# Attention scores contracted over strips of 32 or 64 rows, the mask inside the strip, the loop over head groups written out

## The chip, the cores and the metric

The kernel runs on one core of a Trainium2 chip. The time is the device time of one execution in microseconds (us), here the median of three. The granted TensorE clock is given as a share of full speed: 0.50 is 1.2 GHz and 1.00 is 2.4 GHz.

## What is computed

Two layers of a small network. The first has an attention of 16 heads of 16 columns without a causal mask over 2 sequences of 1024 tokens, a mixture of experts, an attention over whole rows, and the experts again. The second has a causal attention of the same shape (`a1`), a gated network with a Hadamard transform, a causal attention of 32 heads of 8 columns in which four heads share one K and V (`b1`), and the network again. What the change touches is this part:

```python
q, k, v = heads(x @ Wq), heads(x @ Wk), heads(x @ Wv)
scores = jnp.einsum('bhqd,bhkd->bhqk', q, k) * scale
scores = jnp.where(causal, scores, -jnp.inf)       # a1 and b1 alone
attn = jax.nn.softmax(scores, axis=-1)
out = jnp.einsum('bhqk,bhkd->bhqd', attn, v)
```

Both layers work on 2 x 1024 tokens in the attentions named here: 1024 queries by 1024 keys for each head.

## The kernel before

Each phase of the network is a block of hand-ordered programs, one for each engine, tied by semaphores. The function `attention` is used three times: `a0` (head width dh = 16, not causal), `a1` (dh = 16, causal) and `b1` (dh = 8, causal, one K head for four Q heads). The profile's names begin with `a_` for a0 and a1 both, and with `b_` for b1.

**Quads.** Four heads of one sequence are a quad: 8 quads in a0 and a1, 16 in b1. Q and K of a quad lie in SBUF with their contraction rows on the partitions, the high and the low part of the numbers as separate rows: Q high, Q low, Q high against K high, K high, K low, which makes 3·dh rows (48 or 24), then two rows in which Q holds the negated maxima (high and low part) and K holds ones. The rest up to row 96 (`ROWS`) is zero in Q. All four heads are side by side in the free dimension, `Q[u]` is `[P, 4, S]`, and every score matmul contracts over 96 rows. There is a ring of three such buffers.

**Two passes.** The first pass (`scores1`, L865) computes scores for the row maxima in 512-column chunks: 64 for a quad of a0. DVE takes each chunk's maximum, with the mask where the chunk has a diagonal (`maximum`, L990 and L993). When all are there, the negated maxima are transposed on PE (`turn_maxima`, L871), split by DVE and carried by two DMAs into the two rows of Q (`maxima` of SP, L805 and L806). The second pass goes by units, one tile of 128 keys by up to 512 queries for four heads: `scores2` (L880) computes the transposed scores, now less their maxima, and in a tile that crosses the diagonal a 128-row bf16 matmul of an identity with the mask is added in the same PSUM bank (L884). ACT takes the exponential (L968), and `product` (L899) multiplies with V, for four heads at once in four column tiles of the array, shown as one row x8 with its weight loads. A quad has 16 units in a0 and 12 in a1 and b1, 8 of these 12 with a diagonal.

**The order of the work.** While the second pass of one quad runs, the chunks of the first pass of the next one are spread over its gaps by a table of columns (`gap_of`), the first of them (`early`) even one quad ahead. Scores of both passes have a ring of three PSUM banks each: PE waits at L862 for a bank that DVE has read, at L879 for one that ACT has read. Before the first quad stands a prologue with all chunks of quad 0. SP's queue issues, for each quad, the seven DMAs of the quad two ahead (L793 three for Q, L796 a copy of two zero rows of Q, L798 three for K) and the two maxima rows. PE starts a quad by waiting for the maxima rows (`m_in`).

**The loop.** `over_quads` (L775) writes the first quad out, puts three quads in the body of a `Fori` loop, and writes the rest out. In a0 and a1 the loop runs once. In b1 it runs four times, with three turns back.

Of the kernel before, what the change touches and what calls it, by code (L numbers as in the profile page):

```python
# [407 lines left out]


def qkv(nc, name, xn, weight, first, dh, q_scr, k_scr, k_rows, V, v_cols,  # L410
# [13 lines left out]
    with Phase(nc, name) as ph:  # L424
# [28 lines left out]
        with nc.Block() as block:  # L453
# [28 lines left out]
            def _(pool):  # L482
                if not rms:
                    set_constant_rows(pool, first, first_set)
                if rms:
# [133 lines left out]
def attention(nc, name, first, q_scr, k_scr, V, O, ident, masks, dh, scale, causal):  # L619
# [84 lines left out]
    with Phase(nc, name) as ph:  # L704
        Q = [first[0]] + [ph.sb(f"Q{u}", [P, 4, S], F32R) for u in range(1, R)]
        K = [first[1]] + [ph.sb(f"K{u}", [P, kh, S], F32R) for u in range(1, R)]
        VS = [ph.sb(f"VS{u}", [P, ST, kh, 32]) for u in range(R)]
# [1125 lines left out]
```

## Time and profile before

| | |
|---|---|
| median of three executions | 2921.86 us (2921.22 to 2924.17) |
| span of the profiled execution | 2922.6 us |
| quads of a0 | 200.9 to about 590 us |
| quads of a1 | 1574 to about 1850 us |
| quads of b1 | 2142.5 to 2723.6 us |
| PE busy | 2572.4 us, 88% |
| DVE busy | 1848.8 us, 63% |
| ACT busy | 1308.7 us, 45% |

The profiled execution's own time and its span are the same to within what lies around the span; the median of the timed executions is 0.7 us below the span. In the rows below a matmul's length is modelled and holds its way through the array, so that of two matmuls that follow each other the distance of their starts is the cost, and the length tells the clock: 0.63 us for 512 columns at 1.2 GHz, 0.39 us at 2.4 GHz.

### The profile page before, as it was taken

How to read it: one execution, taken by the hardware profiler on the slowest of the kernel's cores; microseconds unless marked ns; L12 is line 12 of the kernel's file. 1: busy time of each engine (PE TensorE's matmuls, PEld its weight loads, DVE VectorE, ACT ScalarE, POOL GpSimd, SP SyncE). 2: the span in 40 equal slices, each digit the busy share in tenths (PEclk: the TensorE clock that was granted, in tenths of full speed). 3: DMA queues.
4: the chain of work that ended last, by engine and by line, in shares of the span. 5: the costliest groups of instructions: out<-in, count | busy, mean ns of one | idle time of the engine just before them, and what ended most of it. 6: DMA issues, size and time to landing. Idle time of an engine off the chain costs nothing. (4 is left out here: it accounts for less than half of the span.)

```text
span 2922.6 us, 43756 instructions
## 1 busy us (share of the span) xinstructions
PE 2572.4 (88%) x14384; PEld 1762.2 (60%) x14384; DVE 1848.8 (63%) x4604; ACT 1308.7 (45%) x2492; POOL 298.8 (10%) x338
## 2 busy tenths in 40 slices
PE   4689999969997886999769999798699999999798
PEld 2445555458886775788754555587555555555587
DVE  4488888366565544755547776456577677775455
ACT  3416666733332332333222666422146556566432
POOL 2310000052001102400020000220200000000110
PEclk8769999989997997999876999799779999999799
DMA  2341311020000001100043331000301000010000
GB/s 74 129 53 23 46 23 24 1 64 18 1 0 18 1 0 35 45 1 0 14 137 47 46 48 22 25 21 9 87 16 17 16 16 15 11 19 3 29 15 29
DMA packets 54933, 87.86 MB, mean 30 GB/s; under 512 B 8752, under 2 KB 35376, under 8 KB 54704
## 3 DMA queue, kind: packets, MB, share of 16 engines
q1 hardware_dynamic: 54768, 85.87, 14.2%
q8 instruction: 78, 1.28, 0.2%
q14 instruction: 87, 0.71, 0.1%
HBM read 58.58 MB, written 25.17 MB: 29 GB/s over the span
## 5 line engine op out<-in xcount | busy, mean ns | idle before, releaser
L968 ACT ACTIVATE a_at_PR<-a_at_s 128x512 f32<-128x512 f32 (+3 forms) x896 | 444.3, 552 | 285.9 <-PE a_at_s L880 218.6
L993 DVE TENSOR_REDUCE a_at_mxp<-a_at_s 128x1 f32<-128x512 f32 x640 | 405.5, 683 | 91.1 <-PE a_at_s L865 89.8
L968 ACT ACTIVATE b_at_PR<-b_at_s 128x512 f32<-128x512 f32 (+3 forms) x768 | 353.2, 492 | 212.4 <-PE b_at_s L884 151.6
L990 DVE CUSTOM_DVE_ANT_0 b_at_junk<-b_at_s,b_at_mask 128x128 bf16<-128x128 f32 (+3 forms) x512 | 242.2, 487 | 92.5 <-PE b_at_s L865 86.4
L865 PE MATMUL a_at_s<-a_at_K,a_at_Q 96*128 96x512 f32 (+1 forms) x560 | 233.0, 434 | 1.2 <-DVE a_at_mxp L990 0.9
L899 PE MATMUL a_at_o<-a_at_PR,a_at_VS 128*32 128x512 f32 (+3 forms) x1792 | 219.0, 561 | 0.0
L993 DVE TENSOR_REDUCE b_at_mxp<-b_at_s 128x1 f32<-128x512 f32 x256 | 176.2, 688 | 61.7 <-PE b_at_s L865 42.2
L880 PE MATMUL a_at_s<-a_at_Q,a_at_K 96*128 96x512 f32 (+2 forms) x560 | 210.7, 394 | 3.9 <-ACT a_at_PR L968 3.6
L865 PE MATMUL b_at_s<-b_at_K,b_at_Q 96*128 96x512 f32 (+1 forms) x480 | 191.5, 428 | 15.5 <-DVE b_at_mxp L993 13.0
L865 PE MATMUL a_at_s<-a_K,a_Q 96*128 96x512 f32 (+1 forms) x336 | 153.3, 518 | 44.3 <-DMA a_K<-k 43.3
L220 PE MATMUL m_py<-m_e_w2hi,m_hhi 128*128 128x256 f32 x576 | 168.6, 293 | 15.3 <-issue 15.3
L220 PE MATMUL m_pg<-m_xhi,m_e_w1hi 128*128 (+1 forms) x432 | 172.3, 399 | 10.4 <-DVE m_hf L1345 8.7
L865 PEld LDWEIGHTS a_at_s<-a_at_K,a_at_Q 96*128 96x128 f32 x560 | 109.2, 199 | 115.3 <-DVE a_at_mxp L993 68.0
L880 PE MATMUL b_at_s<-b_at_Q,b_at_K 96*128 96x512 f32 (+1 forms) x480 | 173.5, 372 | 0.5 <-ACT b_at_PR L968 0.2
L220 PE MATMUL m_pg<-m_xlo,m_e_w1hi 128*128 (+1 forms) x432 | 173.0, 400 | 0.0
L220 PE MATMUL m_pg<-m_xhi,m_e_w1lo 128*128 (+1 forms) x432 | 172.9, 400 | 0.0
L899 PE MATMUL b_at_o<-b_at_PR,b_at_VS 128*32 128x512 f32 (+3 forms) x1536 | 167.9, 510 | 0.0
L220 PE MATMUL m_py<-m_e_w2hi,m_hlo 128*128 128x256 f32 x576 | 167.9, 291 | 0.0
L220 PE MATMUL m_py<-m_e_w2lo,m_hhi 128*128 128x256 f32 x576 | 167.1, 290 | 0.0
L990 DVE CUSTOM_DVE_ANT_0 a_at_junk<-a_at_s,a_at_mask 128x128 bf16<-128x128 f32 (+3 forms) x256 | 120.7, 487 | 55.5 <-PE a_at_s L865 54.3
L1335 DVE SCALAR_TENSOR_TENSOR X<-m_py,m_cw,X 128x256 f32 x288 | 119.5, 477 | 56.4 <-PE m_py L220 56.4
L865 PEld LDWEIGHTS b_at_s<-b_at_K,b_at_Q 96*128 96x128 f32 x480 | 94.0, 203 | 90.1 <-DVE b_at_mxp L993 36.6
(341 smaller groups left out, 5470.1 us busy)
## 6 DMA issues: line engine op xcount, KB each, us to landing
a_at_Q<-q SPq DMA_DIRECT2D x30, 256.0 KB
a_at_K<-k SPq DMA_DIRECT2D x30, 256.0 KB
m_e_st<-in_moe_w SPq DMA_DIRECT2D x18, 368.0 KB, 3.2
a_Q<-q SPq DMA_DIRECT2D x18, 256.0 KB
a_K<-k SPq DMA_DIRECT2D x18, 256.0 KB
m_e_st<-in_moe_w SPq DMA_DIRECT2D x18, 256.0 KB, 3.4
q<-a_p_qhi SPq DMA_DIRECT2D x16, 256.0 KB, 2.1
q<-a_p_qlo SPq DMA_DIRECT2D x16, 256.0 KB, 2.2
```

Source lines behind the costliest of these rows:

```text
L220: last = pe.matmul(out, a, b, start=start and n == 0 and m == 0, stop=stop and n == len(pairs) - 1 and m == 2)
L865: pe.matmul(s1[:, bank1(q, n), 0:wide], Q[u][0:ROWS, h, qt * P:(qt + 1) * P], K[u][0:ROWS, h % kh, kc * CH:kc * CH + wide], start=True, st ...
L880: ins = pe.matmul(s2[:, bank, first:CH], K[u][0:ROWS, h % kh, kt * P:(kt + 1) * P], Q[u][0:ROWS, h, c * CH + first:(c + 1) * CH], start=Tr ...
L899: ins = pe.matmul(o[32 * h:32 * h + 32, c, q0:CH], VS[u][:, kt, h % kh, :], PR[:, n % 4, h, q0:CH], start=kt == 0, stop=n in ends)
L968: act.activation(PR[:, n % 4, h, q0:CH], s2[:, bank2(q, n, h), q0:CH], ACT.Exp, scale=scale).then_inc(p_ready, 1)
L990: dve.tensor_tensor_reduce(junk[:, bank, 0:cols], s1[:, bank, 0:cols], mask[:, CH - cols:CH], 1.0, NEG, ALU.add, ALU.max, to).then_inc(s1_ ...
L993: dve.tensor_reduce(to, s1[:, bank, 0:cols], AX.X, ALU.max).then_inc(s1_free, 1)
L1335: ins = dve.scalar_tensor_tensor(out=x, in0=py[:, t, :], scalar=cw[:, tok, e], in1=x, op0=ALU.mult, op1=ALU.add)
```

## The change

The four heads of a quad are laid out in strips of partitions. With dh = 16 a strip has 64 rows: two strips (`NS` = 2) with two heads each (`HS` = 2). With dh = 8 a strip has 32 rows: four strips with one head each. A score matmul reads only its head's strip, and in it 3·dh rows in the first pass (48 or 24) and 3·dh + 2 in the second (50 or 26), so neighbouring matmuls stand in different row ranges of the array. In b1 the shared K head is loaded into each of the four strips. The padding to 96 rows goes, and with it the zeros and the copy of L796.

The mask is added inside the strip: an identity of 128 rows cannot stand there, so it is cut into `NS` pieces (`pick`, `veil`), each contracted over the strip's 64 or 32 rows, and all added in the same bank. One mask matmul becomes two in a1 and four in b1: 256 become 512, and 512 become 2048.

The order of heads and chunks now alternates between strips. The loads of a quad become 6·NS DMAs, 12 in a0 and a1 and 24 in b1 (one third to one quarter of the size each), the maxima rows 2·NS. `over_quads` writes every quad out.

```diff
+def strip_rows(dh):
+    return 64 if 3 * dh + 2 > 32 else 32
+def set_ones(pool, keys, done):
+    pool.memset(keys[:, :, :].bitcast(F32), 1.0).then_inc(done, 1)
...
+    STRIP = strip_rows(dh)
+    NS = P // STRIP
+    HS = 4 // NS
+    order = [s * HS + slot for slot in range(HS) for s in range(NS)]
...
-    chunks = [(h, qt, kc) for h in range(4) for qt in range(ST) for kc in range(2)
-              if not causal or kc * CH < (qt + 1) * P]
+    chunks = [(s * HS + slot, qt, kc) for slot in range(HS) for qt in range(ST) for kc in range(2)
+              for s in range(NS) if not causal or kc * CH < (qt + 1) * P]
...
+    def strip(h, rows):
+        base = h // HS * STRIP
+        return slice(base, base + rows)
...
-            quad((0, 0))
-            with eng.Fori(0, (NQ - 3) // R) as j:
-                for r in range(R):
-                    quad((j, 1 + r))
-            for n in range(1 + (NQ - 3) // R * R, NQ):
+            for n in range(NQ):
                 quad((0, n))
...
-                    sp.dma_start(f(Q[u][mrow:mrow + 2, :, :]), f(Q[u][ROWS - 2:ROWS, :, :])).then_inc(qk_in[u], 16)
...
+                    for s in range(NS):
+                        hq = slice(s * HS, (s + 1) * HS)
+                        hk = hq if kh == 4 else slice(0, 1)
+                        for part, row in ((0, 0), (1, dh), (0, 2 * dh)):
+                            at = slice(s * STRIP + row, s * STRIP + row + dh)
+                            sp.dma_start(f(Q[u][at, :, :]), q_scr[part, bass.ds(i, 1), hq].rearrange(
+                                "o h p n -> p (o h) n")).then_inc(qk_in[u], 16)
...
-                    sp.dma_start(f(Q[u][mrow:mrow + 1, :, :]), f(mhi[:, u, :])).then_inc(m_in, 16)
-                    sp.dma_start(f(Q[u][mrow + 1:mrow + 2, :, :]), f(mlo[:, u, :])).then_inc(m_in, 16)
+                    for s in range(NS):
+                        row, tiles = s * STRIP + mrow, slice(s * HS * ST, (s + 1) * HS * ST)
+                        sp.dma_start(f(Q[u][row:row + 1, :, :]), f(mhi[tiles, u, :])).then_inc(m_in, 16)
+                        sp.dma_start(f(Q[u][row + 1:row + 2, :, :]), f(mlo[tiles, u, :])).then_inc(m_in, 16)
...
-                    pe.matmul(s1[:, bank1(q, n), 0:wide], Q[u][0:ROWS, h, qt * P:(qt + 1) * P],
-                              K[u][0:ROWS, h % kh, kc * CH:kc * CH + wide], start=True, stop=True).then_inc(s1_full, 1)
+                    rows, slot = strip(h, 3 * dh), h % HS
+                    pe.matmul(s1[:, bank1(q, n), 0:wide], Q[u][rows, slot, qt * P:(qt + 1) * P],
+                              K[u][rows, slot, kc * CH:kc * CH + wide], start=True, stop=True).then_inc(s1_full, 1)
...
-                    ins = pe.matmul(s2[:, bank, first:CH], K[u][0:ROWS, h % kh, kt * P:(kt + 1) * P],
-                                    Q[u][0:ROWS, h, c * CH + first:(c + 1) * CH], start=True, stop=not diagonal(n))
+                    rows, slot = strip(order[m], mrow + 2), order[m] % HS
+                    ins = pe.matmul(s2[:, bank, first:CH], K[u][rows, slot, kt * P:(kt + 1) * P],
+                                    Q[u][rows, slot, c * CH + first:(c + 1) * CH], start=True, stop=not diagonal(n))
                     if diagonal(n):
-                        ins = pe.matmul(s2[:, bank, q0:q0 + P], ident_bf[:, :], mask_kq[:, :], start=False, stop=True)
+                        whole = strip(order[m], STRIP)
+                        for a in range(NS):
+                            ins = pe.matmul(s2[:, bank, q0:q0 + P], pick[whole, a, :], veil[whole, a, :],
+                                            start=False, stop=a == NS - 1)
```

PE's program at the start of b1's first quad, before: a scores2 of quad 0 (`b1_at_s2<-b1_Q0,b1_K0`), its mask, then a scores1 of quad 1. A fresh scores2 stands behind each.

```order
L880 MATMUL b1_at_s2<-b1_Q0,b1_K0 128x512
L884 MATMUL b1_at_s2<-b1_at_mask_kq,b1_at_ident_bf 128x128
L865 MATMUL b1_at_s1<-b1_at_K1,b1_at_Q1 128x512
L880 MATMUL b1_at_s2<-b1_Q0,b1_K0 128x512
L884 MATMUL b1_at_s2<-b1_at_mask_kq,b1_at_ident_bf 128x128
L865 MATMUL b1_at_s1<-b1_at_K1,b1_at_Q1 128x256
L880 MATMUL b1_at_s2<-b1_Q0,b1_K0 128x512
L884 MATMUL b1_at_s2<-b1_at_mask_kq,b1_at_ident_bf 128x128
L865 MATMUL b1_at_s1<-b1_at_K1,b1_at_Q1 128x512
```

The same place in the changed kernel:

```order
L903 MATMUL b1_at_s2<-b1_Q0,b1_K0 128x512
L908 MATMUL b1_at_s2<-b1_at_veil,b1_at_pick 128x128 x4
L887 MATMUL b1_at_s1<-b1_at_K1,b1_at_Q1 128x512
L903 MATMUL b1_at_s2<-b1_Q0,b1_K0 128x512
L908 MATMUL b1_at_s2<-b1_at_veil,b1_at_pick 128x128 x4
L887 MATMUL b1_at_s1<-b1_at_K1,b1_at_Q1 128x512
L903 MATMUL b1_at_s2<-b1_Q0,b1_K0 128x512
L908 MATMUL b1_at_s2<-b1_at_veil,b1_at_pick 128x128 x4
L887 MATMUL b1_at_s1<-b1_at_K1,b1_at_Q1 128x512
```

Each mask is four matmuls now. The scores around it are as wide as before, apart from the order of the chunks, and stand in the strips of different heads.

SP's queue at b1's first quads, before (two maxima rows of quad 0, then the loads of quad 2 and the rows of quad 1):

```order
L805 DMA b1_Q0<-b1_at_mhi 1x32x128
L806 DMA b1_Q0<-b1_at_mlo 1x32x128
L793 DMA b1_at_Q2<-q8 8x4x1024 x3
L796 DMA b1_at_Q2<-b1_at_Q2 2x4096
L798 DMA b1_at_K2<-k8 8x1024 x3
L805 DMA b1_at_Q1<-b1_at_mhi 1x32x128
L806 DMA b1_at_Q1<-b1_at_mlo 1x32x128
```

The same place in the changed kernel:

```order
L817 DMA b1_Q0<-b1_at_mhi 1x8x128
L818 DMA b1_Q0<-b1_at_mlo 1x8x128
L817 DMA b1_Q0<-b1_at_mhi 1x8x128
L818 DMA b1_Q0<-b1_at_mlo 1x8x128
L817 DMA b1_Q0<-b1_at_mhi 1x8x128
L818 DMA b1_Q0<-b1_at_mlo 1x8x128
L817 DMA b1_Q0<-b1_at_mhi 1x8x128
L818 DMA b1_Q0<-b1_at_mlo 1x8x128
L804 DMA b1_at_Q2<-q8 8x1024 x3
L808 DMA b1_at_K2<-k8 8x1024 x3
L804 DMA b1_at_Q2<-q8 8x1024 x3
L808 DMA b1_at_K2<-k8 8x1024 x3
```

The two maxima rows have become eight DMAs of eight tiles each, and the seven of a load 24, of which the first twelve are shown.

## Rows read from the trace of the kernel before

**Rows 1.** the page: busy us, share and instructions of each engine

```profile
PE 2572.4 (88%) x14384; PEld 1762.2 (60%) x14384; DVE 1848.8 (63%) x4604; ACT 1308.7 (45%) x2492; POOL 298.8 (10%) x338
```

**Rows 2.** windows: us; busy us and count per engine; granted clock

```profile
150.00:200.00 50.00, 43.84 (x75) 21.20 (x75) 43.64 (x75) 0.00 (x0) 7.36 (x5) 0.50 0.33 42
...
250.00:300.00 50.00, 49.91 (x267) 26.17 (x266) 42.05 (x78) 34.63 (x67) 0.61 (x1) 1.00 0.26 34
...
2200.00:2250.00 50.00, 49.53 (x339) 28.52 (x336) 39.05 (x136) 33.06 (x73) 0.24 (x1) 1.00 0.08 13
```

**Rows 3.** timeline of a unit of a0: start, us, engine, line, operation

```profile
263.10 1.07 PE L899 MATMUL a_at_o<-a_at_PR,a_at_VS 128*32 128x512 f32 x8
...
264.10 0.50 PE L865 MATMUL a_at_s<-a_at_K,a_at_Q 96*128 96x512 f32 x1
...
264.44 0.39 PE L880 MATMUL a_at_s<-a_at_Q,a_at_K 96*128 96x512 f32 x1
...
264.63 2.48 DVE L993 TENSOR_REDUCE a_at_mxp<-a_at_s 128x1 f32<-128x512 f32 x4 [0.55 <-PE a_at_s L865]
...
265.83 0.40 PE L880 MATMUL a_at_s<-a_at_Q,a_at_K 96*128 96x512 f32 x1
...
266.15 1.07 PE L899 MATMUL a_at_o<-a_at_PR,a_at_VS 128*32 128x512 f32 x8
```

**Rows 4.** timeline of b1 at the higher clock, around one mask

```profile
2217.96 0.40 PE L880 MATMUL b_at_s<-b_at_Q,b_at_K 96*128 96x512 f32 x1
...
2218.19 0.10 PEld L884 LDWEIGHTS b_at_s<-b_at_mask_kq,b_at_ident_bf 128*128 128x128 bf16 x1 [0.16 <-issue]
...
2218.56 0.33 PE L880 MATMUL b_at_s<-b_at_Q,b_at_K 96*128 96x384 f32 x1
```

**Rows 5.** timeline of PE, b1's first quad

```profile
2142.48 0.63 PE L880 MATMUL b_at_s<-b_Q,b_K 96*128 96x512 f32 x1
...
2143.57 0.63 PE L880 MATMUL b_at_s<-b_Q,b_K 96*128 96x512 f32 x1
...
2151.41 1.94 PE L899 MATMUL b_at_o<-b_at_PR,b_at_VS 128*32 128x512 f32 x8
...
2153.27 0.45 PE L865 MATMUL b_at_s<-b_at_K,b_at_Q 96*128 96x256 f32 x1
```

**Rows 6.** timeline of PE, a0's first quad

```profile
203.49 0.63 PE L880 MATMUL a_at_s<-a_Q,a_K 96*128 96x512 f32 x1
...
203.91 0.63 PE L865 MATMUL a_at_s<-a_at_K,a_at_Q 96*128 96x512 f32 x1
...
204.62 0.39 PE L865 MATMUL a_at_s<-a_at_K,a_at_Q 96*128 96x512 f32 x1
```

**Rows 7.** timeline of b1 after the first turn of its loop

```profile
2292.37 0.69 DVE L993 TENSOR_REDUCE b_at_mxp<-b_at_s 128x1 f32<-128x512 f32 x1 [5.76 <-issue]
...
2295.85 1.94 PE L899 MATMUL b_at_o<-b_at_PR,b_at_VS 128*32 128x512 f32 x8
...
2301.00 1.94 PE L899 MATMUL b_at_o<-b_at_PR,b_at_VS 128*32 128x512 f32 x8
...
2302.87 0.58 PE L865 MATMUL b_at_s<-b_at_K,b_at_Q 96*128 96x256 f32 x1
```

**Rows 8.** timeline of SP's queue in b1

```profile
2209.33 0.52 SPq L805 DMA_DIRECT2D b_at_Q<-b_at_mhi  x1
...
2214.43 1.14 SPq L793 DMA_DIRECT2D b_at_Q<-q  x3
...
2279.66 0.52 SPq L805 DMA_DIRECT2D b_at_Q<-b_at_mhi  x1
...
2324.41 0.52 SPq L805 DMA_DIRECT2D b_at_Q<-b_at_mhi  x1
...
2688.57 0.50 SPq L805 DMA_DIRECT2D b_Q<-b_at_mhi  x1
```

More of the change, by code:

```diff
@@ L222, in three_terms, with setup @@
     return last
-def setup(nc, ident, masks):
+def setup(nc, ident, mask_qk):
     with Phase(nc, "setup") as ph:
@@ L483, in _ @@
                 if not rms:
-                    set_constant_rows(pool, first, first_set)
+                    set_ones(pool, first[1], first_set)
                 if rms:
@@ L704, in attention @@
     with Phase(nc, name) as ph:
-        Q = [first[0]] + [ph.sb(f"Q{u}", [P, 4, S], F32R) for u in range(1, R)]
-        K = [first[1]] + [ph.sb(f"K{u}", [P, kh, S], F32R) for u in range(1, R)]
+        Q = [first[0]] + [ph.sb(f"Q{u}", [P, HS, S], F32R) for u in range(1, R)]
+        K = [first[1]] + [ph.sb(f"K{u}", [P, HS, S], F32R) for u in range(1, R)]
         VS = [ph.sb(f"VS{u}", [P, ST, kh, 32]) for u in range(R)]
-        mask_qk = masks[0]
-        ident_bf, mask_kq = ph.sb("ident_bf", [P, P], BF16), ph.sb("mask_kq", [P, P], BF16)
         mask = ph.sb("mask", [P, CH])
+        pick32, veil32 = ph.sb("pick32", [P, NS, P]), ph.sb("veil32", [P, NS, P])
+        pick, veil = ph.sb("pick", [P, NS, P], BF16), ph.sb("veil", [P, NS, P], BF16)
         junk = ph.sb("junk", [P, RING, CH], BF16)
@@ L829, in _ @@
                     pool.memset(VS[v][:, :, :, :], 0.0).then_inc(cleared, 1)
-                pool.tensor_copy(ident_bf[:, :], ident[:, :]).then_inc(cleared, 1)
-                pool.tensor_copy(mask_kq[:, :], masks[1][:, :]).then_inc(cleared, 1)
+                pool.memset(pick32[:, :, :], 0.0).then_inc(cleared, 1)
+                pool.memset(veil32[:, :, :], 0.0).then_inc(cleared, 1)
                 pool.wait_ge(cleared, R + 2)
+                for s in range(NS):
+                    part = slice(s * STRIP, (s + 1) * STRIP)
+                    pool.affine_select(out=pick32[part, :, :], in_=pick32[part, :, :], compare_op=ALU.not_equal, fill=1.0,
+                                       base=0, pattern=[[STRIP, NS], [-1, P]], channel_multiplier=1).then_inc(cleared, 1)
+                    pool.affine_select(out=veil32[part, :, :], in_=veil32[part, :, :], compare_op=ALU.is_ge, fill=NEG,
+                                       base=0, pattern=[[-STRIP, NS], [1, P]], channel_multiplier=-1).then_inc(cleared, 1)
+                pool.wait_ge(cleared, R + 2 + 2 * NS)
+                pool.tensor_copy(pick[:, :, :], pick32[:, :, :]).then_inc(cleared, 1)
+                pool.tensor_copy(veil[:, :, :], veil32[:, :, :]).then_inc(cleared, 1)
                 for v in range(R):
@@ L965, in quad @@
                         act.wait_ge(pv_done, nu * number(q) + (n + 1))
-                        for h in range(4):
-                            act.wait_ge(s2_full, 4 * nu * number(q) + (4 * n + h + 1))
-                            act.activation(PR[:, n % 4, h, q0:CH], s2[:, bank2(q, n, h), q0:CH], ACT.Exp,
+                        for m, h in enumerate(order):
+                            act.wait_ge(s2_full, 4 * nu * number(q) + (4 * n + m + 1))
+                            act.activation(PR[:, n % 4, h, q0:CH], s2[:, bank2(q, n, m), q0:CH], ACT.Exp,
                                            scale=scale).then_inc(p_ready, 1)
@@ L1712, in heads @@
             with ExitStack() as phases:
-                first = [phases.enter_context(nc.sbuf_tensor(f"{name}_{n}0", [P, heads, S], F32R))
-                         for n, heads in (("Q", 4), ("K", k.shape[2]))]
+                first = [phases.enter_context(nc.sbuf_tensor(f"{name}_{n}0", [P, 4 * strip_rows(dh) // P, S], F32R))
+                         for n in "QK"]
                 V = phases.enter_context(nc.sbuf_tensor(f"{name}_V", [P, q.shape[1], ST, k.shape[2] * dh], F32))
```

54 lines of the change are left out of this document (24 added, 30 removed).

## The prediction

> **What bounds the kernel now.** I read the page's busy times first: PE is busy 88% of the span, no other engine above 63% [rows 1]. Then the stages that hold the changed function, by windows [rows 2]. In steady quads of a0 and b1 PE is busy 49.91 and 49.53 us of 50, DVE 42.05 and 39.05, ACT 34.63 and 33.06, at a granted clock of 1.00 (2.4 GHz): PE bounds them, and a1, which is built the same way. The prologue of a0 is different: DVE is busy 43.64 of 50 with its 64 maxima, and the clock stands at 0.50 (1.2 GHz).
>
> Then one unit of a0 [rows 3]. A product starts at 263.10, the next at 266.15, so a unit lasts 3.05 us: 1.0 of product and 2.05 of eight scores. The six slots from 264.44 to 265.83 give .23 us for one 512-column score at 2.4 GHz. DVE idles .55 us until the first score behind the product, so it waits on PE, and holds it in turn by its ring of three banks. With the mask [rows 4], scores2 to the next scores2 over one mask and one scores1 is .60 us (2217.96 to 2218.56); two scores alone are .46, so one mask costs .14.
>
> At 1.2 GHz the same rows look different. At b1's start [rows 5] scores2, mask and scores1 take 1.09 us, and two scores in a0's first quad 0.85 (.42 from 203.49 to 203.91, doubled) [rows 6]: a mask costs .24. A product there takes 1.94 instead of 1.07. After b1's first loop edge [rows 7] two products are 5.15 us apart, against about 2.9 in a warm quad of 35.15 us with 12 units.
>
> The clock carries this forecast, so what PE did before it rose. In a0 [rows 6] it rose between 203.91 (a score's record 0.63) and 204.62 (0.39), after 3.7 us of unmasked 96-row scores back to back. In b1 the scores with masks left it at 1.2 GHz from 2142.48 until the first 128-row product at 2151.41; the 256-column score behind it takes 0.45 [rows 5], where a cold one takes 0.58, as behind the second product after the edge [rows 7]. There two products were not enough. So a busy PE with 96-row scores and masks stayed low for 9 us. What 50 or 26 rows do no row shows.
>
> **The change, part by part.**
>
> *Loops written out.* Only b1 runs its loop more than once. SP's maxima lie 35.17 us apart without an edge (70.33 for the two intervals from 2209.33); across the first edge it is 44.75, and the eleven intervals from 2279.66 to 2688.57 are 408.91 against 11 x 35.17 = 386.9, so the three edges cost 22 in all [rows 8]. At an edge DVE stands 5.76 us on its own code and PE then runs a cold stretch [rows 7]. Gone: -22.
>
> *Scores in strips.* Shorter rows do not shorten a score that runs alone: it streams the same 128 weight columns and up to 512 columns. What may be gained is that scores of neighbouring strips run at once; no row shows it, so the gain of a pair lies between 0 and one slot (.23 warm, .42 cold). In a0 the order becomes one s1 and one s2 in strip 0, then in strip 1. The ring of three banks then sets the cycle: from the product's end .53 to DVE's first maximum (264.10 to 264.63), .62 for one maximum (a fourth of 2.48) and .13 for its signal until the fourth scores1 starts, .23 for the scores2 behind it, .32 to the product (265.83 to 266.15), 1.0 of product: 2.83 us, or 2.94 with a slower last pair, against 3.05. That is -.11 to -.22 in 16 units of 7 quads, -12 to -25; I take **-18**. Bound below: 0 without overlap.
>
> *Masks.* Each masked scores2 gets 2 mask matmuls in a1 (32 more per quad) and 4 in b1 (96 more per quad), each with its own weight load. One more mask warm costs at least the columns, a fourth of a score slot (.058), and at most the load's record, .10 [rows 4]; I take .085, nearer the load, since weights and stream change each time. b1: 96 x .085 = +8.2 per quad. Against it about 37 pairs of unmasked neighbours in different strips, at half a slot (.125): -4.6. Sum +3.6 per quad, 15 quads with both passes: +54. a1: +2.7 of masks, and 29 pairs at .10 give -2.9: about 0, **-3** in all.
>
> *DMAs.* The first load of b1 is 24 issues instead of 7. At .38 each (three in 1.14) [rows 8] that is 9.1 us instead of 2.7, of which the bytes hide about half: +3.5 (bounds 0 to 6.4). In a the bytes, not the issues, set the load: 0. The maxima rows are 8 DMAs per quad in b1 instead of 2, issued .57 apart [rows 8]: the last is issued at +4.0, not +.56. SP turns to the next load, which waits for the quad's last scores2, 5.1 us after the first issue (2209.33 to 2214.43). The last row still has 1.1 us to land in; before it had 4.5. I count 0, since the turn comes a few chunks earlier now; upper bound 1.5 x 15 = 22. All scores2 of the quad stand behind PE's wait for these rows, and ACT and DVE behind them.
>
> *Constants, order of heads, unrolled code.* POOL makes the strips' masks once, ahead of the prologues' end: covered by the load and the prologue, about 5 us if not. The Q rows' copy goes: SP has room.
>
> **The sum with the clock as before:** -22 - 18 - 3 + 54 + 3.5 = +14.5, on the profiled span of 2922.6, which is within 1 us of the median: about **2936**. Without any overlap a0 gives up 18, a1 22 (32 masks of .085 over 7 quads, and the 3) and b1 69: 3045.
>
> **The clock.** Now b1 at 1.2 GHz throughout. A unit with 96-row scores is 5.15 there [rows 7], so 12 are 61.8. Extra masks, at least a fourth of .42 = .10 each, at most .24; I take .12, near the lower end, since a second mask follows on the same bank without the gap of the first: 96 x .12 = +11.5. Overlap, 37 pairs at .33 of the .42: -12. So 61.3 per quad, 981 for 16, less 10 for the last one without scores1: 971, where before they take 15 x 35.17 + 22 + about 31 for the last, 581. That is **+390**, bounds +310 (all pairs, masks at .10) to +570 (no overlap). It holds the edges' 22 already. a0 stands at -15 and a1 at +10, for a later rise in each (about four more cold units at 2.2 in a1, one or two in a0), and the load at +3.5: 2922.6 + 390 - 15 + 10 + 3.5 = 3311, rounded to **3300**. I choose this case because b1 is where the rows shrink most, 96 to 24 and 26, while the masks, beside which even 96-row scores stayed low, become four times as many; the one thing that raised the clock, the product, stays the same and is 1.94 of a unit of about 5.1.
>
> The Trainium skill, page TensorE: Matmul & The Clock Gate, Part 1, speaks of a clock released by how busy the PE has been, and does not say that rows count. By that rule a PE that is busy 8 of 8 us would be at 2.4 GHz; the trace disagrees at b1's start, where it stays at 1.2. By the page the sum would be the 2936 above; it is one of the rivals.
>
> **The rivals.**
>
> *The clock as before, all stages (T), 2936.* For it: the rise in b1 came with a product, which is unchanged, and only near idle stretches lowered it. Against: the scores lose rows. Chance .24.
>
> *Faster (F).* The strips' scores truly run together, and the masks hide in another strip's score. Place: b1's 37 pairs per quad. At .20 a pair (-7.4) and masks at .058 (+5.6), b1 gains 1.8 per quad, -27; a0 -25, a1 -10, loops -22, load +3.5: **2842** at most, about 2870 with half of the a terms and of b1's. It decides once b1's quads cost less than 39.5 / 15 = 2.6 us more, where the other terms outweigh them: with masks at .085 a pair must give .15. It needs the clock too. Chance .08. The same skill page, Part 3, measures four row tiles of 32 rows at 3.07 times the pace of one; by that the pairs give almost a whole slot, the F case. No row here shows two row tiles at once.
>
> *a1 cold too (S2).* Its scores carry masks like b1's, and their rows fall from 96 to 48 and 50; products may not lift it then. 12 x 5.15 + 32 x .12 - 29 x .2 = 60 per quad against 35.1: +25 x 8 = 200, in place of +10: **3490**. Chance .20.
>
> *a0 cold too (R).* There unmasked 96-row scores alone raised the clock; with 48 and 50 rows they may not. Unit: 8 x .42 + 1.86 = 5.2, with overlap about 4.55, +1.5 for 128 units = 192, and the 15 of gain lost: **3700**. Chance .15.
>
> **Numbers.** b1 alone cold .33, T .24, S2 .20, R .15, F .08. What this kernel's measurement tells from no change is about 0.2%, 6 us. Faster: F and nearly a third of T, .15; same: .06 from T; slower: the rest, .79. The range leaves out R (.15) and the part of F and T below 2900 (about .05): 2900 to 3560. The likeliest case's own range is 3220 to 3480.
>
> **What would show it.** In the profile after: granted clock of b1's steady windows 0.50, score records .63, products 1.94, quads of 61 us; a0's at 1.00 with units of 2.83 to 2.94. The forecast falls if b1's products read 1.07; then quads of about 38.7 say T, under 35 say F. Two scores of neighbouring strips that start less than .1 us apart show the overlap; SP's maxima 35 us apart throughout show the edges gone. PE idle behind a DMA at a quad's start would show the late rows.

## The result, and the profile after

The changed kernel takes 3283.69 us (median of four, 3272.29 to 3299.8) against 2921.54 before, a ratio of 1.1238 with a 95% interval of 1.1203 to 1.1272. The forecast was 3300, with b1 at 1.2 GHz. The profiled execution took 3287.87 us, its span is 3286.2. Two lines of the page, busy times and granted clock in 40 slices:

```profile
PE 2933.1 (89%) x16176; PEld 1844.8 (56%) x16176; DVE 1846.0 (56%) x4604; ACT 1306.3 (40%) x2492; POOL 269.0 (8%) x349
...
PEclk7679999799979899976667579865555555555699
```

PE is as busy as before in share (89%, 88% in [rows 1]) and 361 us longer; DVE and ACT have the same work. The clock of the slices stands at 5 through the whole of b1, and between 5 and 9 in a1.

Windows of the kernel after (us; busy us and count of PE, PEld, DVE, ACT, POOL; granted clock; DMA share; GB/s), against [rows 2]:

```profile
150.00:200.00 50.00, 46.07 (x82) 22.33 (x83) 46.20 (x79) 0.82 (x2) 0.00 (x0) 0.50 0.33 43
...
250.00:300.00 50.00, 48.79 (x280) 19.60 (x272) 43.12 (x80) 35.23 (x69) 0.61 (x1) 1.00 0.26 38
...
1650.00:1700.00 50.00, 48.95 (x293) 23.71 (x293) 29.95 (x110) 24.07 (x55) 0.61 (x1) 0.67 0.32 42
...
2200.00:2250.00 50.00, 49.60 (x311) 25.86 (x309) 25.88 (x88) 22.74 (x50) 0.00 (x0) 0.50 0.05 13
```

a0's steady quads are at 1.00, with DVE at 43.12 of 50 instead of 42.05. a1 has a mean of 0.67, b1 0.50. PE is busy all the while.

By stage, from the first score of the prologue to the last transposed output, in us (the quads are the distances of the first products of neighbouring quads):

| stage | before | after | quads before | quads after |
|---|---|---|---|---|
| a0 | 437.3 | 428.5 | 49.9 | 50.9 for the first, then 48.2 |
| a1 | 312.0 | 388.9 | 35.1 | 41.4 to 48.1 |
| b1 | 616.5 | 925.5 | 35.1, 42.3 to 43.7 at an edge | 56.4 |

The three differences are -8.8, +76.9 and +309.0, together 377.1. The last matmul comes 363.6 us later, so that 13.5 us were gained elsewhere, 9 of them between a0 and a1, which no run here explains.

A unit of a0, where [rows 3] answer (start, us, engine, line, operation):

```profile
339.94 1.06 PE L924 MATMUL a_at_o<-a_at_PR,a_at_VS 128*32 128x512 f32 x8
...
340.94 0.50 PE L887 MATMUL a_at_s<-a_at_K,a_at_Q 48*128 48x512 f32 x2
...
341.28 0.40 PE L903 MATMUL a_at_s<-a_at_Q,a_at_K 50*128 50x512 f32 x2
...
341.47 2.48 DVE L1018 TENSOR_REDUCE a_at_mxp<-a_at_s 128x1 f32<-128x512 f32 x4 [0.61 <-PE a_at_s L887]
...
341.74 0.39 PE L903 MATMUL a_at_s<-a_at_Q,a_at_K 50*128 50x512 f32 x1
...
342.56 0.39 PE L903 MATMUL a_at_s<-a_at_Q,a_at_K 50*128 50x512 f32 x1
...
342.88 1.07 PE L924 MATMUL a_at_o<-a_at_PR,a_at_VS 128*32 128x512 f32 x8
```

A product starts at 339.94 and the next at 342.88, 2.94 us instead of 3.05. The two scores2 of the row at 341.28 take 0.40 together, no more than the single one at 341.74 (0.39), and the two scores1 at 340.94 take 0.50: scores of different strips do run at once.

b1 in a steady quad, where [rows 5] answer best, since both are at 1.2 GHz:

```profile
2325.75 0.79 PE L887 MATMUL b_at_s<-b_K,b_Q 24*128 24x512 f32 x1
2325.75 0.79 PE L903 MATMUL b_at_s<-b_at_Q,b_at_K 26*128 26x512 f32 x1
2326.35 0.65 PE L908 MATMUL b_at_s<-b_at_veil,b_at_pick 32*128 32x128 bf16 x4
2326.93 1.08 PE L924 MATMUL b_at_o<-b_at_PR,b_at_VS 128*32 128x256 f32 x8
...
2330.83 1.94 PE L924 MATMUL b_at_o<-b_at_PR,b_at_VS 128*32 128x512 f32 x8
```

A scores1 and a scores2 start at 2325.75 together; a 512-column record of 0.79 is the lower level, as 0.63 is (at the higher one the two lengths are 0.50 and 0.39). The product begins .58 behind the first of the four masks, which was at 2326.35.

SP's first maxima row of two neighbouring quads in b1 ([rows 8]):

```profile
2348.28 0.64 SPq L817 DMA_DIRECT2D b_Q<-b_at_mhi  x1
...
2404.68 0.63 SPq L817 DMA_DIRECT2D b_at_Q<-b_at_mhi  x1
```

They lie 56.40 us apart, as in all middle quads of b1; there is no edge any more.

a1, in two windows that follow each other:

```profile
1578.00:1594.00 16.00, 14.75 (x123) 7.50 (x122) 12.50 (x44) 9.78 (x24) 0.00 (x0) 1.00 0.01 4
...
1595.00:1625.00 30.00, 29.83 (x149) 12.95 (x148) 14.70 (x49) 12.45 (x27) 0.61 (x1) 0.50 0.39 52
```

PE is busy 14.75 of 16 and 29.83 of 30 us, and DVE busy 12.50 of 16 us in the first, 14.70 of 30 in the second. The clock fell from 1.00 to 0.50 between them, although PE was busy 44.6 of these 46 us.

### The profile page after: what moved, and what is told of

Same layout as the page of the kernel before. It is cut to its first block and busy times, and to the rows that moved or that the text cites. A ratio compares the mean times of both kernels' runs of the same rounds, so it can differ in the third digit from the quotient of the medians.

```text
span 3286.2 us, 45105 instructions
## 1 busy us (share of the span) xinstructions
PE 2933.1 (89%) x16176; PEld 1844.8 (56%) x16176; DVE 1846.0 (56%) x4604; ACT 1306.3 (40%) x2492; POOL 269.0 (8%) x349
## 5 line engine op out<-in xcount | busy, mean ns | idle before, releaser
L1015 DVE CUSTOM_DVE_ANT_0 b_at_junk<-b_at_s,b_at_mask 128x384 bf16<-128x384 f32 (+3 forms) x512 | 236.5, 489 | 226.9 <-PE b_at_s L887 221.4
L908 PE MATMUL b_at_s<-b_at_veil,b_at_pick 32*128 32x128 bf16 x2048 | 303.0, 313 | 0.0
L924 PE MATMUL b_at_o<-b_at_PR,b_at_VS 128*32 128x512 f32 (+3 forms) x1536 | 288.9, 847 | 0.0
L908 PEld LDWEIGHTS b_at_s<-b_at_veil,b_at_pick 32*128 32x128 bf16 x2048 | 195.5, 144 | 97.2 <-issue 78.1
L887 PE MATMUL b_at_s<-b_at_K,b_at_Q 24*128 24x512 f32 (+2 forms) x480 | 240.5, 696 | 3.9 <-DVE b_at_mxp L1015 3.4
L903 PE MATMUL b_at_s<-b_at_Q,b_at_K 26*128 26x512 f32 (+1 forms) x480 | 240.6, 625 | 0.7 <-ACT b_at_PR L993 0.7
L887 PE MATMUL a_at_s<-a_at_K,a_at_Q 48*128 48x512 f32 (+2 forms) x560 | 222.5, 538 | 10.8 <-DVE a_at_mxp L1015 4.3
L903 PE MATMUL a_at_s<-a_at_Q,a_at_K 50*128 50x512 f32 (+2 forms) x560 | 186.1, 451 | 7.3 <-ACT a_at_PR L993 6.8
L887 PEld LDWEIGHTS b_at_s<-b_at_K,b_at_Q 24*128 24x128 f32 x480 | 109.5, 287 | 145.3 <-issue 93.0
L887 PE MATMUL a_at_s<-a_K,a_Q 48*128 48x512 f32 (+2 forms) x336 | 141.1, 566 | 47.2 <-DMA a_K<-k 39.5
```

The costliest lines, as they stand in the source:

```text
L887: pe.matmul(s1[:, bank1(q, n), 0:wide], Q[u][rows, slot, qt * P:(qt + 1) * P], K[u][rows, slot, kc * CH:kc * CH + wide], start=True, stop= ...
L903: ins = pe.matmul(s2[:, bank, first:CH], K[u][rows, slot, kt * P:(kt + 1) * P], Q[u][rows, slot, c * CH + first:(c + 1) * CH], start=True, ...
L908: ins = pe.matmul(s2[:, bank, q0:q0 + P], pick[whole, a, :], veil[whole, a, :], start=False, stop=a == NS - 1)
L924: ins = pe.matmul(o[32 * h:32 * h + 32, c, q0:CH], VS[u][:, kt, h % kh, :], PR[:, n % 4, h, q0:CH], start=kt == 0, stop=n in ends)
L1015: dve.tensor_tensor_reduce(junk[:, bank, 0:cols], s1[:, bank, 0:cols], mask[:, CH - cols:CH], 1.0, NEG, ALU.add, ALU.max, to).then_inc(s1_ ...
```

## The experiments

Two explanations were put against each other before the first runs: by the clock theory the rows that a score uses decide whether PE stays at 2.4 GHz, by the instruction theory the 2048 small masks and the longer DMA queue make the loss. Each ratio is taken against the kernel before, run beside the variant.

| kernel | us | ratio (95%) | a0 | a1 | b1 |
|---|---|---|---|---|---|
| changed kernel | 3283.69 | 1.1238 (1.1203 to 1.1272) | 428.5 | 388.9 | 925.5 |
| e1 loops | 2900.72 | 0.9924 (0.9910 to 0.9937) | 438.2 | 311.8 | 592.5 |
| e2 short rows | 4021.94 | 1.3756 (1.3735 to 1.3777) | 755.9 | 571.0 | 1133.1 |
| e3 one mask | 3488.64 | 1.1892 (1.1870 to 1.1914) | 451.5 | 512.0 | 980.2 |
| e4 matmuls ahead | 3329.80 | 1.1358 (1.1318 to 1.1399) | 505.8 | 387.5 | 933.2 |
| e5 full strips | 2954.40 | 1.0099 (1.0083 to 1.0116) | 426.4 | 349.4 | 637.7 |
| e6 strips in a0 alone | 2915.54 | 0.9961 (0.9935 to 0.9986) | 449.1 | 311.7 | 592.3 |
| e7 matmuls inside | 3298.11 | 1.1258 (1.1230 to 1.1285) | 433.6 | 400.6 | 925.3 |
| e8 e6 and matmuls | 2899.23 | 0.9927 (0.9899 to 0.9954) | 432.5 | 311.7 | 592.8 |
| e9 e6, full strips | 2884.15 | 0.9875 (0.9859 to 0.9891) | 426.8 | 310.8 | 594.5 |
| e10 masks twice | 3507.92 | 1.2035 (1.1996 to 1.2075) | 450.3 | 413.3 | 1090.8 |
| e11 e9, 128 rows | 2875.61 | 0.9842 (0.9827 to 0.9857) | 426.6 | 307.3 | 588.6 |
| e12 64 rows, no strips | 4005.41 | 1.3713 (1.3692 to 1.3734) | 735.1 | 570.8 | 1113.9 |

The stage times are those of the one profiled execution. For e4 that is the longest (3373.1 us), for e12 the shortest (3974.21). The variants from e3 on come from one generalised kernel, in which a table gives each stage the rows of a strip (`strip`) and the rows that a score is contracted over (`pad`; without it 48, 50, 24 or 26 as in the changed kernel). It also fills Q with zeros once.

**e1, the loops alone.** The theory's simplest term first.

```diff
-            quad((0, 0))
-            with eng.Fori(0, (NQ - 3) // R) as j:
-                for r in range(R):
-                    quad((j, 1 + r))
-            for n in range(1 + (NQ - 3) // R * R, NQ):
+            for n in range(NQ):
                 quad((0, n))
```

> The kernel before with over_quads written out and nothing else. Loop edges as I priced them: b1's three turns back cost 22 us together, so about 2900, ratio 0.9925, and SP's maxima in b1 35.2 us apart throughout with no cold stretch behind an edge. Rival, the edges are refilled by other waits or the longer code costs as much: 2915 to 2925.

2900.72 us, ratio 0.9924: 22 us of 2922. SP's first maxima row across the first of the former edges, in e1:

```profile
2280.67 0.52 SPq L801 DMA_DIRECT2D b_at_Q<-b_at_mhi  x1
...
2315.76 0.52 SPq L801 DMA_DIRECT2D b_at_Q<-b_at_mhi  x1
```

35.09 us, where it was 44.75 [rows 8]. The step held: 22 us by the ratio (18 to 26 by its interval), and 24.0 in b1's stage of the two profiles.

**e2, only the rows.** This is the kernel before with nothing of the strips.

```diff
-                    pe.matmul(s1[:, bank1(q, n), 0:wide], Q[u][0:ROWS, h, qt * P:(qt + 1) * P],
-                              K[u][0:ROWS, h % kh, kc * CH:kc * CH + wide], start=True, stop=True)
+                    pe.matmul(s1[:, bank1(q, n), 0:wide], Q[u][0:mrow, h, qt * P:(qt + 1) * P],
+                              K[u][0:mrow, h % kh, kc * CH:kc * CH + wide], start=True, stop=True)
...
-                    ins = pe.matmul(s2[:, bank, first:CH], K[u][0:ROWS, h % kh, kt * P:(kt + 1) * P],
+                    ins = pe.matmul(s2[:, bank, first:CH], K[u][0:mrow + 2, h % kh, kt * P:(kt + 1) * P],
```

> The kernel before, its loops and its single mask matmuls kept, all heads still at partition 0; only the contraction falls from 96 rows to 3 dh in the first pass (48, 24) and 3 dh + 2 in the second (50, 26). Clock theory (the rows that a score uses decide whether PE stays at 2.4 GHz): the same instruction counts, yet b1 at 0.50 throughout, quads of about 62 us instead of 35.2, b1 +400; a1 mixed or cold, +70 to +200; a0 without concurrent strips possibly cold too, +0 to +275. Sum 3390 to 3800. Instruction theory (the 2048 small masks and the longer DMA queue make the loss): nothing of those is here, so 2922 within 10 us and score records of 0.39.

4021.94 us. Windows of a0, a1 and b1 in e2:

```profile
300.00:350.00 50.00, 50.00 (x146) 23.36 (x145) 24.73 (x40) 21.58 (x37) 0.00 (x0) 0.50 0.04 5
...
2000.00:2050.00 50.00, 50.00 (x173) 23.65 (x165) 20.00 (x65) 17.66 (x37) 0.62 (x1) 0.50 0.26 33
...
3000.00:3050.00 50.00, 48.63 (x164) 21.55 (x156) 19.18 (x60) 16.71 (x35) 0.24 (x1) 0.50 0.04 7
```

PE is busy 50.00 of 50 us in a0 and a1, and the granted clock is 0.50 in all three. The quads are 92.5, 69.7 and 69.7 us. Same instructions, same order, same masks: the instruction theory is out, and fewer rows alone are shown to bring the clock down. It is also slower than the 3800 that I gave at most, in every stage: a0 +319 us (at most +275 expected), a1 +259 (+200), b1 +517 (+400). For b1 these rows of PE say why:

```profile
3004.89 0.62 PE L880 MATMUL b_at_s<-b_at_Q,b_at_K 26*128 26x512 f32 x1
3005.44 0.29 PE L884 MATMUL b_at_s<-b_at_mask_kq,b_at_ident_bf 128*128 128x128 bf16 x1
3005.66 0.79 PE L865 MATMUL b_at_s<-b_at_K,b_at_Q 24*128 24x512 f32 x1
3006.25 0.52 PE L880 MATMUL b_at_s<-b_at_Q,b_at_K 26*128 26x384 f32 x1
```

From the 26-row score to the 128-row mask are .55 us, from there to the 24-row score .22, and .59 on to the next: 1.36 us, where [rows 5] have 1.09 at the same clock with 96 rows. In such a place a mask of 128 rows costs .27 us more between scores of few rows than between scores of 96, and as much in e12 with 64 rows. If all 32 of a quad cost that, they are 8.6 (an estimate), near the distance of 69.7 to the 61.8 that I had taken for a cold quad.

**e3, one 128-row mask per tile.** The changed kernel, with `pick` and `veil` of 128 rows in one piece.

```diff
+    MS = 1 if ONE else NS
...
-                        whole = strip(order[m], STRIP)
-                        for a in range(NS):
+                        whole = slice(0, P) if ONE else strip(order[m], STRIP)
+                        for a in range(MS):
                             ins = pe.matmul(s2[:, bank, q0:q0 + P], pick[whole, a, :], veil[whole, a, :],
-                                            start=False, stop=a == NS - 1)
+                                            start=False, stop=a == MS - 1)
```

> The changed kernel with strips for the scores, but each diagonal tile gets one 128-row mask matmul as before in place of two or four in the strip. Clock theory: b1 stays at 0.50; it gets 96 fewer mask matmuls per quad, of which each costs at most .12 at this clock, but the 128-row mask cannot run beside a score in another strip: quads between 45 and 57 us against 56.4, total 3110 to 3290. a1 less mixed or equal. Instruction theory: b1 falls to under 40 us per quad, granted clock 1.00, total about 2900 to 2950.

3488.64 us, outside both: slower than with four small masks. Windows of a1 and b1 in e3:

```profile
1700.00:1750.00 50.00, 49.98 (x191) 20.24 (x190) 22.91 (x75) 19.93 (x41) 0.62 (x1) 0.50 0.23 32
...
2600.00:2650.00 50.00, 49.34 (x202) 19.44 (x202) 23.17 (x80) 19.31 (x42) 0.00 (x0) 0.50 0.02 7
```

b1's quads are 60.0 us against 56.4, with 96 fewer mask matmuls. a1 is at 0.50 throughout, with quads of 61.5, where the changed kernel went up and down. So the masks inside the strip are cheaper than one over all rows. I had priced them as a loss. a0, whose layout is that of the changed kernel, has a first quad of 60.7 us here.

**e4, matmuls ahead of a1 and b1.** 24 matmuls of 128 rows and 512 columns just ahead of the first quad.

```diff
+                for _n in range(SPIN):
+                    pe.matmul(s2[:, 0, 0:CH], K[0][:, 0, 0:P], K[0][:, 0, 0:CH], start=True, stop=True)
                 over_quads(pe, quad)
```

> The changed kernel with 24 matmuls of 128 rows and 512 columns into a score bank ahead of the first quad of a1 and of b1; nothing reads their results. About 10 us of work in each. If the level, once up, holds with short rows: b1 quads of 36 to 39 us at 1.00, a1 quads of 35 us, total 2930 to 2980. If short rows let it fall again: b1 rises at its start and is back at 0.50 within its first quad, a1 goes up and down as without it, total 3270 to 3310, 10 us more or less than the changed kernel. a1, which in the changed kernel falls to 0.50 while PE is busy, speaks for the second.

3329.80 us (3303.21 to 3373.1). PE at b1's start in e4:

```profile
2276.06 7.57 PE L991 MATMUL b_at_s<-b_K 128*128 128x512 f32 x24
...
2283.57 0.50 PE L918 MATMUL b_at_s<-b_Q,b_K 26*128 26x512 f32 x1
...
2288.75 0.68 PE L918 MATMUL b_at_s<-b_Q,b_K 26*128 26x384 f32 x1
...
2290.92 1.94 PE L939 MATMUL b_at_o<-b_at_PR,b_at_VS 128*32 128x512 f32 x8
```

The 24 matmuls take 7.57 us, the first score behind them has 0.50 and its followers 0.38, and at 2288.75 a 384-column score has 0.68, the lower level: what the burst had raised was lost within 6 us of the strips' scores, ahead of the first product at 2290.92. PE stood idle for .78 us of these 6; in e7 below the level is lost too, and the longest pause is .22. a1 went up and down as before (quads 36.5 to 52.4). The second expectation held in what the clock did; its time did not, as the median is 20 us above the 3310 that I gave at most. Something that I had not meant to test showed as well. The profiled execution is the longest, and its a0, whose layout is that of the changed kernel, has quads of 75.1, 76.1 and 65.4 us before the first of 48.1. Two windows of a0 in e4:

```profile
210.00:260.00 50.00, 50.00 (x177) 21.13 (x177) 28.76 (x52) 23.90 (x45) 0.00 (x0) 0.50 0.00 0
...
420.00:470.00 50.00, 48.83 (x282) 19.72 (x274) 43.26 (x81) 35.86 (x70) 0.62 (x1) 1.00 0.26 38
```

PE is busy in both, at 0.50 first and 1.00 later, with the same instructions. In a0 the strips with 48 and 50 rows hold the higher level once they have it, but come to it at different times with the same instructions. The first quad is 50.9 us in the changed kernel's profile, 60.7 in e3, 64.4 in e6 and 71.4 in e10, all with these strips in a0; with full strips it is 48.8, 49.0 and 48.8 (e5, e9, e11). This may well be what the changed kernel's spread of 28 us is made of, though only one execution of each kernel was profiled; e6 below has the same strips in a0 alone, and a wide spread too.

**e7, matmuls inside b1 and a0.** The same burst, where products already stand between the scores.

```diff
+                    if (number(q), n, m) == (BURST[0], BURST[1], 0):
+                        for _n in range(BURST[2]):
+                            pe.matmul(s2[:, bank, 0:CH], K[u][:, 0, 0:P], K[u][:, 0, 0:CH], start=True, stop=True)
                     ins = pe.matmul(s2[:, bank, first:CH], K[u][rows, slot % KS, kt * P:(kt + 1) * P],
```

> The changed kernel with 16 matmuls of 128 rows by 512 columns ahead of unit 3 of a0's first quad, and 24 ahead of b1's second quad, into a score bank that is overwritten; there products already stand between the scores, other than at b1's start where the level fell 7 us after such a burst. a0: rises in the first quad in every run, all later quads 48.1 us. b1: if short rows with products hold the higher level once they have it, quads of 36 to 39 us, b1 -270, total about 3010; if they cannot hold it, back to 56.4 us within two units, total 3280 to 3300. The second is the likelier, since a1 with 50 rows loses it while PE is busy.

PE in b1's second quad in e7:

```profile
2269.29 7.55 PE L921 MATMUL b_at_s<-b_at_K 128*128 128x512 f32 x24
...
2278.02 1.07 PE L943 MATMUL b_at_o<-b_at_PR,b_at_VS 128*32 128x512 f32 x8
...
2281.79 1.06 PE L943 MATMUL b_at_o<-b_at_PR,b_at_VS 128*32 128x512 f32 x8
...
2284.60 1.07 PE L943 MATMUL b_at_o<-b_at_PR,b_at_VS 128*32 128x512 f32 x8
...
2291.95 0.79 PE L922 MATMUL b_at_s<-b_at_Q,b_at_K 26*128 26x512 f32 x1
```

The three products shown stand at the higher level (1.07 for 512 columns), 3.77 and 2.81 us apart, and a 512-column score at 2291.95 is back at 0.79. The burst ended at 2276.84: with 24 and 26 rows in four strips b1 holds the level for 8 to 15 us after it, not longer. The quads behind are 56.4 us as ever, total 3298.11: the second expectation held. In a0 of the profile the rise came in the first quad (54.5 with the burst in it, then 48.1); whether it does in every execution was not seen.

**e5, full strips.** 64-row strips everywhere, every score over all 64 rows, zeros in the rest of Q.

```diff
+    "a0": {'strip': 64, 'pad': 64},
+    "a1": {'strip': 64, 'pad': 64},
+    "b1": {'strip': 64, 'pad': 64},
...
-                    rows, slot = strip(h, 3 * dh), h % HS
+                    rows, slot = strip(h, PAD or 3 * dh), h % HS
...
+                        if PAD:
+                            sp.dma_start(f(Q[u][s * STRIP + mrow:s * STRIP + mrow + 2, :, :]),
+                                         f(Q[u][s * STRIP + PAD - 2:s * STRIP + PAD, :, :])).then_inc(qk_in[u], 16)
```

> The changed kernel with strips of 64 rows in all three stages, every score contracted over the whole strip, the rest of it zero in Q (64 rows instead of 48, 50, 24, 26), and the zero rows copied again in each load. The values are the same. If the rows that a score is given set the level, whatever stands in them: a1, which with 50 rows went up and down (0.68), holds 1.00 with quads of about 35 us, -70; b1 goes from 0.50 to mixed or 1.00, quads 35 to 50 us instead of 56.4, -100 to -300: 2890 to 3120. If zeros do not count, or only the products do: a1 at +70, b1 at 0.50 with two strips instead of four, so less overlap and half the masks, quads 55 to 65 us: 3250 to 3400.

2954.40 us, 329 less than the changed kernel. In a0 and a1 nothing but rows of zeros was added, with the copy of two of them for each strip in each load; in b1 there are two strips instead of four as well. Windows of a0, a1, and b1 twice in e5:

```profile
300.00:350.00 50.00, 48.85 (x279) 19.30 (x278) 43.23 (x80) 35.57 (x69) 0.94 (x2) 1.00 0.28 42
...
1700.00:1750.00 50.00, 47.68 (x316) 23.26 (x316) 31.96 (x113) 26.12 (x60) 0.61 (x1) 0.77 0.24 34
...
2400.00:2450.00 50.00, 47.68 (x318) 23.15 (x318) 31.66 (x114) 25.86 (x60) 0.24 (x1) 0.77 0.06 14
...
2600.00:2650.00 50.00, 46.49 (x377) 23.12 (x374) 38.04 (x136) 31.47 (x74) 0.24 (x1) 1.00 0.08 15
```

a0 has its rise in the first quad; a1 and b1 go up and down with means of 0.77 in two windows, and in some quads of b1 1.00 throughout, where a quad is 34.4 us, under the 35.1 of before. The first expectation held for the total and for b1. For a1 it did not: I had expected 1.00 with quads of 35 us and 70 us less, and it has quads of 39.3 to 44.1 and 39.5 us less. So 64 rows in two strips are not enough to hold the level there.

**e12, 64 rows without strips.** The layout of before, all quads written out.

```diff
+    "a0": {'strip': 128, 'pad': 64},
+    "a1": {'strip': 128, 'pad': 64},
+    "b1": {'strip': 128, 'pad': 64},
```

A strip of 128 rows is no strip at all: all four heads start at partition 0.

> The kernel before with all quads written out and its scores contracted over 64 rows (zeros in the rest) at partition 0, single mask matmuls, no strips. Between 96 rows (all three stages at 1.00, 2901) and 48 to 26 rows (all at 0.50, 4022). If rows alone decide and strips running at once add nothing to the clock: a1 and b1 as with full strips, going up and down, 2950 to 3100. If what runs at once counts too (two strips of 64 rows make up 128): here lower than with full strips, mostly 0.50: 3400 to 4000.

4005.41 us. Windows of a0 and b1 in e12:

```profile
300.00:350.00 50.00, 50.00 (x147) 23.75 (x140) 24.69 (x40) 20.76 (x36) 0.00 (x0) 0.50 0.00 1
...
3000.00:3050.00 50.00, 50.00 (x169) 23.96 (x172) 21.09 (x67) 17.51 (x37) 0.00 (x0) 0.50 0.07 12
```

0.50 in all quads but the last one of a0 and of b1, which have no scores1 between their products and rise (a0's takes 40.7 us from its first product to its last, where e2's takes 60.7), and quads of 92.5 and 69.7 us as in e2. The second expectation held, with a median 5 us above its range. e5 and e12 feed the same 64 rows to each score. In two strips they keep a0 at 1.00, in one place they leave it at 0.50. a0 has no mask, so what one matmul is given does not decide its level alone. In the strips two scores run at once, and between them they also reach over all 128 rows of the array. Which of the two counts was not separated: no run has both strips in use but one score at a time.

**e10, the masks twice.** `range(2 * NS)` with `a % NS` in the loop over the mask pieces.

> The changed kernel with every strip mask matmul issued twice (the mask is added twice; the exponentials stay zero there): 128 more per quad in b1, 64... 32 more in a1. In b1 at 0.50 a matmul of 128 columns that nothing overlaps costs .105 to .12: +13 to +15 per quad, 69 to 72 us against 56.4, total +200 to +240 in b1. If the other strips' scores hide most of a mask: +3 to +8 per quad.

b1's quads are 66.6 us, +10.2 for 128 more matmuls: .080 each at 1.2 GHz, between the two expectations, and b1 as a whole is 165 us longer. A window of b1 in e10:

```profile
2500.00:2600.00 100.00, 99.25 (x678) 57.99 (x680) 41.16 (x141) 35.40 (x76) 0.47 (x2) 0.50 0.06 17
```

Total 3507.92. At that price the 96 masks that the change adds cost 7.7 us of a quad of 56.4.

**e6, e8, e9, e11, towards a faster kernel.** Strips in a0 alone, a1 and b1 as before, all quads written out; e8 with a burst of 16 in a0, e9 with full 64-row strips in a0, e11 with 128 rows in a1 and b1 too. The table of e11:

```diff
+LAYOUTS = {
+    "a0": {'strip': 64, 'pad': 64},
+    "a1": {'strip': 128, 'pad': 128},
+    "b1": {'strip': 128, 'pad': 128},
+}
```

> Strips in a0 alone; a1 and b1 with 96 zero-padded rows and one mask matmul as in the kernel before, all quads written out. Clock theory with overlap in a0: loops -22 (as e1), a0 -11 when its clock rises early, a1 and b1 as before: 2886 to 2892 where it rises early, up to 60 us more where a0 stays at 0.50 for some quads, as it did with quads of 75 us in the run with 24 extra matmuls. If the strips cost something of their own in a0 (more DMAs, order): 2900 or more also with an early rise.

> As the hybrid (strips in a0 alone), with 16 matmuls of 128 rows ahead of unit 3 of a0's first quad. About 5 us of extra work. If a0's late rise is a matter of what PE does there: no run with slow first quads, 2888 to 2896 with a small spread. If the hybrid alone already rises early in all its runs, it is the faster of the two by 3 to 6 us.

e6 took between 2891.21 and 2967.26 us in twelve executions: the late rise of a0 (64.4 us for its first quad in the profile) eats the gain. The burst of e8 brings this to 2890.19 to 2917.74, median 2899.23, no better than the loops alone (2900.72), and not the small spread of 2888 to 2896 that I expected.

> Strips in a0 alone, its scores contracted over the whole 64-row strip (zeros added), a1 and b1 with 96 rows and one mask as before, all quads written out. With full strips a0 had its rise in the first quad and 426.4 us from its first score to its end, against 438.2 in the kernel with only the loops written out (2900.7). So 2889, ratio 0.9885, with a spread as small as before's. If the early rise was luck: a spread up to 60 us as in the first hybrid.

> As e9, with a1 and b1 contracted over 128 zero-padded rows instead of 96. If more rows raise the level sooner: a1 and b1 start at 1.2 GHz for about 9 us of their first quad, where the scores could run at 2.4: up to 4 us less in each, 2880 to 2886. If the prologues and masked scores stay low all the same, or the level is only a matter of products there: 2889 as e9.

e9 took 2884.15 us (2880.37 to 2887.59), a0 426.8 us, its first quad 49.0: rows of zeros do what the burst could not. e11 took 2875.61, ratio 0.9842, and is the fastest kernel of this study, 1.6% under the kernel before. The first 8 us behind the first product of b1, in e9 and in e11:

```profile
2134.00:2142.00 8.00, 8.00 (x32) 3.76 (x31) 2.75 (x12) 2.48 (x6) 0.00 (x0) 0.51 0.00 0
```

```profile
2130.00:2138.00 8.00, 8.00 (x55) 4.10 (x53) 5.89 (x21) 5.07 (x11) 0.00 (x0) 1.00 0.01 3
```

0.51 with 96 rows and 1.00 with 128: 32 matmuls against 55. With 128 rows a1 is 3.5 and b1 5.9 us shorter than in e9, some more than the 4 us each that I gave at most. In e11 the rise comes 2 us ahead of b1's first product, between two scores1 among masks:

```profile
2127.30 0.78 PE L902 MATMUL b_at_s<-b_at_K,b_at_Q 128*128 128x512 f32 x1
...
2129.03 0.47 PE L902 MATMUL b_at_s<-b_at_K,b_at_Q 128*128 128x512 f32 x1
...
2130.52 1.06 PE L939 MATMUL b_at_o<-b_at_PR,b_at_VS 128*32 128x512 f32 x8
```

## Why the prediction was right

**The loops** (-22): -22 by the ratio of e1, -24 in b1's stage. Right.

**a0** (-15 in the forecast, -18 with an early rise): -8.8, with a unit of 2.94, the slower end of my 2.83 to 2.94, and a first quad of 50.9. With full strips, where the rise is early, a0 is 11.4 us under e1's. The mechanism, scores of two strips at once until DVE's ring sets the pace, is in the rows; the size is at the low end. That the rise can come late, by up to 200 us in the profile of e4, was in no term.

**a1** (+10 for a later rise): +76.9. This is the step that failed. I let the rise come later and then hold, as the only falls that I had seen stood behind near idle stretches. It fell again and again with PE busy. The rival in which a1 stays cold gave +200; the truth lay between, with a mean clock of 0.68 from its first product on, which I had given no case. What makes it fall stays open. a0 holds the level with the same 48 and 50 rows in the same two strips; a1 has masks and narrower scores as well, and no run takes these apart. More rows help (e5, 349.4 us), a 128-row mask hurts (e3, 512.0 us).

**b1** (+390, 61.3 us per quad): +309, 56.4 us per quad, at 0.50 throughout as said. The whole lies at the lower edge of the term's own bounds of +310 to +570 (summed from its terms over 16 quads the lower one is +303). Three terms are off. The base, 61.8 us for a cold quad with 96-row scores, is 7.9 too low for short rows: e2 has 69.7, for the most part since a 128-row mask among them costs .27 more. The strips' overlap gives 9.7 with one 128-row mask per tile, from 69.7 to 60.0 (e3), where I took 12. And the step from there to masks in the strip, which I priced at +11.5, is -3.6, from 60.0 to 56.4: it is off by 15.1, the largest of the three. Each further mask does cost something, .080 (e10) where I took .12. At that price 96 are 7.7, and without them a quad would be 48.7, an estimate, 21 under e2: once no 128-row mask stands in the tiles, the overlap is worth more than the 12 I took. The sum came near because a base that was too low and masks that were too dear stood against each other.

**The clock as the carrier.** I had argued it from b1's masked scores, which stayed low for 9 us with PE busy. e2 shows it with the rows alone, and e5 and e12 that the same 64 rows hold a0's level in two strips and not in one place. One reason that I gave for b1 does not stand: the product is not the one thing that raises the clock. In e11 it rises ahead of the first product, and in b1 of the changed kernel it stays low through 16 quads of products. The sentence of the Trainium skill, page TensorE: Matmul & The Clock Gate, Part 1, by which the throttle is set by how busy the PE has been, does not hold here if busy means occupied in time: PE is busy 49.60 of 50 us at 0.50 in b1. Part 3 of the same page, on row tiles that run at once, agrees with the common starts at 2325.75.

**The DMAs.** b1's first load (+3.5) does not show: from a1's end to b1's first score it is 254.9 us after, 256.1 before. b1's eight maxima rows, issued .67 apart and not .57, caused no wait of PE for a DMA in b1's quads, at 56.4 us each. Whether they would at 35 us was not seen: in e5, with four rows per quad, there are quads of 34.4.

**The total.** The profiled span is 3286, my sum before rounding 3311: a0 +6, a1 +67, b1 -81, and -17 for the rest (-14 against the +3.5 of the load). The nearness is owed in part to errors that cancel.

## What to carry to other kernels

Before cutting the rows of a matmul, ask what they do for TensorE's clock: rows of zeros made no score longer here (neighbouring scores start .43 us apart at 1.2 GHz with 48 and 50 rows in e2, with 64 in e12 and with 96 before), and in a1 alone they took 39.5 us off the changed kernel. Compare score records at both levels, not busy shares, since PE looks equally busy at either. Where matmuls of few rows are wanted for their overlap, fill their strips, keep everything between them in strips too, and measure the spread, since a level that is reached early in one execution and late in the next makes a median a poor witness. Even full strips paid in a0 alone, which has no masks (426.8 us in e9, 438.2 with 96 rows in e1); in a1 and b1 they lost to 96 rows in one place (349.4 and 637.7 in e5, 311.8 and 592.5 in e1).

## What was not expected of the hardware

- The granted clock falls under a busy PE: in a1 of the changed kernel from 1.00 (14.75 of 16 us busy) to 0.50 (29.83 of 30).
- A 128-row mask between scores of few rows costs more than between scores of 96: 1.36 us for score, mask and score at 1.2 GHz in e2, 1.09 with 96 rows [rows 5]. The two scores alone take .85 in either.
- Between scores in 32-row strips, four masks of 32 rows beat one of 128: 56.4 against 60.0 us per quad.
- Zeros count as rows: a1 with 14 to 16 more rows of zeros in each 64-row strip took 349.4 us (e5), without them 388.9 (387.5 to 400.6 in e4 and e7, which have the same strips).
- 128 rows instead of 96 let the clock rise earlier: 1.00 against 0.51 behind b1's first product.
